# Table entries read four at a time, expert tile pairs transposed three ahead, and row scatters placed earlier in one fused network kernel

### Which function is being tuned?

```python
x = x + attn0(_layernorm(x), ...)    # 8 heads, gamma * out + x
x = x + ffn0(_layernorm(x), ...)     # 64 experts, 6 per token, hidden 96, and a shared expert
x = x + attn1(_layernorm(x), ...)    # table lookup, softmax weights, projection
x = x + ffn1(_layernorm(x), ...)     # 8 experts, 2 per token, hidden 512

# ffn0, x is (2048, 128)
scores = sigmoid(x @ gate_w)
_, topk_idx = top_k(scores + gate_bias, 6)
topk_w = take_along_axis(scores, topk_idx, 1)
topk_w = topk_w / (topk_w.sum(-1, keepdims=True) + 1e-20) * 2.5
mask = zeros((T, 64)).at[arange(T)[:, None], topk_idx].set(topk_w)
def body(acc, expert):
    g, u, d, m = expert
    return acc + (silu(x @ g) * (x @ u)) @ d * m[:, None], None
```

### What does the change do?

Four table entries at a time are read by one call, every second pair on SyncE, ScalarE and TensorE and every fourth tile on GpSimd. The transposed pairs get a third buffer, and TensorE transposes pair i+3 in iteration i. ScalarE starts a tile's load ahead of copying a result out. The scatters of blocks 0 and 2 are placed ahead of norm scales that they stood behind.

```diff
-        XQ = [sb(f"XQ{i}", [P, 2 * P], f32, experts) for i in range(2)]
+        XQ = [sb(f"XQ{i}", [P, 2 * P], f32, experts) for i in range(2)] + [TQ[:, 0:2 * P]]
...
+        def four_loaded(engine, row, n, top):
+
+            at = row * 2 * P + 4 * n
+            loaded = nc.values_load_multi_w_load_instructions(table[0:1, at:at + 4], engines=(engine,), min_val=0, max_val=top)
+            return loaded[1]
...
             def pair_in(i):
 
+                nonlocal blocks
+                if i % 2 == 0:
+                    blocks = four_loaded(mybir.EngineType.SP, 1, i // 2, BLOCKS0)
                 if i >= NXP:
                     sp.wait_ge(sem("pair_turned"), i - NXP + 1)
-                block = sp.value_load(table[0:1, 2 * P + 2 * i:2 * P + 2 * i + 1], min_val=0, max_val=BLOCKS0)
-                sp.dma_start(XP[i % NXP][:, 0, :], slots0_dram[ds(block, 1)].squeeze(0)).then_inc(
+                sp.dma_start(XP[i % NXP][:, 0, :], slots0_dram[ds(blocks[2 * (i % 2)], 1)].squeeze(0)).then_inc(
                     sem(f"xp_loaded{i % NXP}"), 16)
...
             pair_turned(1)
+            pair_turned(2)
             pair_gates(0)
             for i in range(PAIRS0):
-                experts = pair_experts(i)
+                if i % 2 == 0:
+                    experts = four_loaded(mybir.EngineType.PE, 0, i // 2, E0 - 1)
                 if i + 1 < PAIRS0:
                     pair_gates(i + 1)
-                if i + 2 < PAIRS0:
-                    pair_turned(i + 2)
-                pair_down(i, experts)
+                if i + 3 < PAIRS0:
+                    pair_turned(i + 3)
+                pair_down(i, experts[2 * (i % 2):2 * (i % 2) + 2])
...
+                if i + NXP < PAIRS0:
+                    odd_in(i + NXP)
                 if i >= 1:
                     pair_out(i - 1)
-                if i + NXP < PAIRS0:
-                    odd_in(i + NXP)
             pair_out(PAIRS0 - 1)
...
             for j in range(2 * PAIRS0):
-                expert = pool.value_load(table[0:1, j:j + 1], min_val=0, max_val=E0 - 1)
+                if j % 4 == 0:
+                    experts = four_loaded(mybir.EngineType.Pool, 0, j // 4, E0 - 1)
                 if j >= 4:
                     pool.wait_ge(sem("pair_gates"), j // 2 - 1)
-                gp.tensor_copy(WQ[j % 4][:, :], W0GU[:, ds(expert, 1), :].squeeze(1)).then_inc(sem("wq_ready"), 1)
+                gp.tensor_copy(WQ[j % 4][:, :], W0GU[:, ds(experts[j % 4], 1), :].squeeze(1)).then_inc(sem("wq_ready"), 1)
...
+            pool.wait_ge(sem("padded"), 48)
+            chunk_dispatch(0)
             chunk_scale(2 * NC - 3, "moments3", NC - 2)
             chunk_scale(2 * NC - 2, "moments2", NC - 1)
-            pool.wait_ge(sem("padded"), 48)
-            chunk_dispatch(0)
             chunk_dispatch(1)
+            chunk_dispatch(2)
             chunk_scale(2 * NC - 1, "moments3", NC - 1)
-            chunk_dispatch(2)
             chunk_dispatch(3)
...
                 dve.wait_ge(sem("pair_turned"), i + 1)
-                if i >= 2:
-                    dve.wait_ge(sem("pair_gates"), i - 1)
-                v.tensor_copy(XQ[i % 2][:, :], PS[:, (i % 2) * BANK:(i % 2) * BANK + 2 * P]).then_inc(sem("xq_ready"), 1)
+                if i >= 3:
+                    dve.wait_ge(sem("pair_gates"), i - 2)
+                v.tensor_copy(XQ[i % 3][:, :], PS[:, (i % 2) * BANK:(i % 2) * BANK + 2 * P]).then_inc(sem("xq_ready"), 1)
```

More of the change, by code:

```diff
@@ L357, in _ @@
             load(W0D[:, :, :], a["w0d"], "w0d_loaded")
+            blocks = ()
             def pair_in(i):
+                nonlocal blocks
+                if i % 2 == 0:
+                    blocks = four_loaded(mybir.EngineType.SP, 1, i // 2, BLOCKS0)
                 if i >= NXP:
                     sp.wait_ge(sem("pair_turned"), i - NXP + 1)
-                block = sp.value_load(table[0:1, 2 * P + 2 * i:2 * P + 2 * i + 1], min_val=0, max_val=BLOCKS0)
-                sp.dma_start(XP[i % NXP][:, 0, :], slots0_dram[ds(block, 1)].squeeze(0)).then_inc(
+                sp.dma_start(XP[i % NXP][:, 0, :], slots0_dram[ds(blocks[2 * (i % 2)], 1)].squeeze(0)).then_inc(
                     sem(f"xp_loaded{i % NXP}"), 16)
@@ L652, in pair_gates @@
                     w = WQ[(2 * i + k) % 4]
-                    mm(PS[0:H0, (2 + i % 2) * BANK + k * P:(2 + i % 2) * BANK + (k + 1) * P], w[:, 0:H0], XQ[i % 2][:, x],
+                    mm(PS[0:H0, (2 + i % 2) * BANK + k * P:(2 + i % 2) * BANK + (k + 1) * P], w[:, 0:H0], XQ[i % 3][:, x],
                        start=True, stop=True)
-                    last = mm(PS[0:H0, (4 + i % 2) * BANK + k * P:(4 + i % 2) * BANK + (k + 1) * P], w[:, H0:2 * H0], XQ[i % 2][:, x],
+                    last = mm(PS[0:H0, (4 + i % 2) * BANK + k * P:(4 + i % 2) * BANK + (k + 1) * P], w[:, H0:2 * H0], XQ[i % 3][:, x],
                               start=True, stop=True)
                 last.then_inc(sem("pair_gates"), 1)
-            def pair_experts(i):
-                return [pe.value_load(table[0:1, 2 * i + k:2 * i + k + 1], min_val=0, max_val=E0 - 1) for k in range(2)]
             def pair_down(i, experts):
@@ L929, in pair_out @@
                     "p (k d) -> p k d", d=P)).then_inc(sem("yp_ready"), 1)
+            blocks = ()
             def odd_in(i):
+                nonlocal blocks
+                if i % 2 == 0:
+                    blocks = four_loaded(mybir.EngineType.Activation, 1, i // 2, BLOCKS0)
                 if i >= NXP:
                     act.wait_ge(sem("pair_turned"), i - NXP + 1)
-                block = act.value_load(table[0:1, 2 * P + 2 * i + 1:2 * P + 2 * i + 2], min_val=0, max_val=BLOCKS0)
-                act.dma_start(XP[i % NXP][:, 1, :], slots0_dram[ds(block, 1)].squeeze(0)).then_inc(
+                act.dma_start(XP[i % NXP][:, 1, :], slots0_dram[ds(blocks[2 * (i % 2) + 1], 1)].squeeze(0)).then_inc(
                     sem(f"xp_loaded{i % NXP}"), 16)
@@ L1428, in _ @@
             pair_turned_out(1)
+            pair_turned_out(2)
             for i in range(PAIRS0):
@@ L1434, in _ @@
                    ALU.mult).then_inc(sem("pair_hidden"), 1)
-                if i + 2 < PAIRS0:
-                    pair_turned_out(i + 2)
+                if i + 3 < PAIRS0:
+                    pair_turned_out(i + 3)
                 if 2 <= i < 2 + MATCHES:
```

### What did one profiled run look like?

The page is one execution under the profiler, slowest core; times in us unless marked ns, Lnnn a source line. Parts: engine busy times, 40 slices in busy tenths (PEclk is TensorE's granted clock), DMA queues, the critical chain, the costliest instruction groups (busy, mean ns, idle before and its releaser), DMA issues.

```text
span 1133.1 us, 18639 instructions
## 1 busy us (share of the span) xinstructions
PE 755.7 (67%) x5996; PEld 433.0 (38%) x5996; DVE 692.7 (61%) x1389; ACT 440.5 (39%) x570; POOL 393.0 (35%) x505
## 2 busy tenths in 40 slices
PE   4432899988988988726577778701435355369993
PEld 2202222222222222212477777601121223269993
DVE  5788899988998998643155554323363654234442
ACT  1340588767767766601033333300000001045551
POOL 5000000225215324446033333277353515425553
PEclk9755799999999999958799999955565665679997
DMA  4999999999701000051644444311011101113335
GB/s 162 283 276 294 297 388 300 281 305 312 248 1 36 22 1 28 30 123 47 254 122 120 122 119 135 102 51 51 23 37 28 42 19 41 40 32 50 50 49 133
DMA packets 79485, 143.17 MB, mean 126 GB/s; under 512 B 10320, under 2 KB 73136, under 8 KB 77632
## 3 DMA queue, kind: packets, MB, share of 16 engines
q1 hardware_dynamic: 55088, 119.33, 34.9%
q0 software_dynamic: 12784, 17.40, 6.7%
q10 hardware_dynamic: 11520, 5.25, 1.7%
HBM read 116.76 MB, written 101.34 MB: 192 GB/s over the span
## 4 chain that ended last, share of the span: by engine, by line
PE 49%; DVE 26%; issue 7%; another core or an unknown queue 6%; ACT 4%; POOL 4%; DMA 3%; SPq 0%; POOLq 0%; ACTq 0%; DVEq 0%
PE PS L518 9%; PE PS L503 7%; PE PS L825 6%; PE PS L493 5%; PE PS L653 5%; DVE PS L1319 4%; PE PS L655 3%; PE PS L835 3%; DVE XQ L1395 3%; ACT PB L903 3%; DVE X L1448 2%; POOL GB L1110 2%; DVE small L1244 2%; PE PS L641 2%
## 5 line engine op out<-in xcount | busy, mean ns | idle before, releaser
L1319 DVE TENSOR_SCALAR PS<-PS 128x1024 f32<-128x1024 f32 x256 | 303.2, 1227 | 27.6 <-PE PS L493 23.3
L903 ACT ACTIVATE PB<-PS 128x1024 f32<-128x1024 f32 x256 | 259.7, 1023 | 138.9 <-PE PS L503 130.5
L518 PE MATMUL PS<-PB,VS 128*32 128x256 f32 x2048 | 166.0, 396 | 1.7 <-ACT PB L903 1.7
L1076 POOL DMA_INDIRECT slots_scratch<-XN,slot x96 | 93.7, 976 | 75.7 <-ACT PB L903 54.9
L493 PE MATMUL PS<-QS,KP 64*128 64x512 bf16 x512 | 100.8, 391 | 22.2 <-ACT PB L903 17.0
L503 PE MATMUL PS<-QM,KP 64*128 64x512 bf16 x512 | 101.9, 395 | 14.6 <-DVE PS L1319 14.5
L1097 POOL COPY WQ<-W0GU 128x192 f32 x160 | 59.7, 374 | 134.6 <-PE PS L655 106.8
L1110 POOL DMA_INDIRECT GB<-y_scratch,slotc x96 | 91.5, 953 | 36.3 <-issue 28.6
L1395 DVE COPY XQ<-PS 128x256 f32<-128x256 f32 x80 | 34.0, 425 | 95.2 <-PE PS L641 95.2
L653 PE MATMUL PS<-XQ,WQ 128*96 128x128 f32 x320 | 65.8, 288 | 29.9 <-DVE XQ L1395 27.0
L1085 POOL TENSOR_TENSOR X<-X,TQ 128x256 f32<-128x256 f32 x8 | 5.8, 723 | 226.4 <-DVE TQ L1270 226.4
(11 more groups left out here) (264 smaller groups left out, 1203.9 us busy)
## 6 DMA issues: line engine op xcount, KB each, us to landing
y_scratch<-YP SPq DMA_DIRECT2D x80, 128.0 KB, 1.8
slots_scratch<-slots_scratch SPq DMA_DIRECT2D x1, 8768.0 KB
W0GU<-in_w0gu SPq DMA_DIRECT2D x1, 6144.0 KB, 43.9
XP<-slots_scratch SPq DMA_DIRECT2D x80, 64.0 KB, 1.8
XP<-slots_scratch ACTq DMA_DIRECT2D x80, 64.0 KB, 2.0
W1GU<-in_w1gu SPq DMA_DIRECT2D x1, 4096.0 KB, 12.8
W0D<-in_w0d SPq DMA_DIRECT2D x1, 3072.0 KB, 16.5
XG<-slots_scratch SPq DMA_DIRECT2D x39, 68.5 KB
```

Of the source, the lines that this page charges most:

```text
L518: last = mm(PS[32 * j:32 * j + 32, at + q.start:at + q.stop], VS[:, n, g * HG + j, :], PB[u // 2 % 3][:, 2 * (j % 2) + j // 2, q], start=( ...
L903: A(PB[u // 2 % 3][:, 2 * hp:2 * hp + 2, :], pair_banks(u).rearrange("p (j q) -> p j q", j=2), ACT.Exp).then_inc(sem("exp_done"), 1)
L1076: gp.indirect_dma_start(slots0_dram.rearrange("b p d -> (b p) d"), bass.IndirectOffsetOnAxis(ap=slot0[:, t, k:k + 1], axis=0), XN[:, t, 0: ...
L1319: TS_(pair_banks(u), pair_banks(u), 4.0, 0.0, ALU.mult, ALU.max).then_inc(sem("relu_done"), 1)
```

### How long did it take before?

| What | Value |
|---|---|
| Median of 3 runs (lowest to highest) | 1136.12 us (1133.32 to 1140.0) |
| The profiled execution: its time, its span | 1134.88 us, 1133.1 us |
| Span shares: PE, DVE, ACT, POOL | 67%, 61%, 39%, 35% |
| First transpose of the pair loop, last down projection | 560.7 us, 732.6 us |
| GpSimd idle between the last gather and the next norm's scale | 909 to 931 us, 21.11 us |
| First load of the second mixture's tiles issued | 999.06 us |

### What happened to the run time?

Change in run time: +0.91%.

The changed kernel is slower: 1140.63 us (median of 23 runs, 1134.84 to 1147.7) against 1130.64 us for the kernel before in the same measurements, ratio 1.0091 with a 95% interval of 1.007 to 1.0112, about 10 us. The forecast was 1117 us.

What follows compares the result with a forecast made beforehand. The prediction took TensorE to bound the pair loop, with table reads filling its gap. It put 18 us on the loop's 80 pairs and 1 us on the scatters, and forecast 1117 us, range 1105 to 1131.

Steps and rivals of the forecast that it cites:

- The gap: TensorE's idle time before the next gates in the pair loop: 26.1 us over 70 pairs, the most the loop can give.
- a second cause: In the pair loop, VectorE's copy of the transposed pair, ending at 613.89, close behind the table reads in delaying TensorE's gates.
- every second gap goes and the other one shrinks: TensorE's idle time before the gates falls by two thirds to three quarters, 18 us for the 80 pairs.
- a read of four costs about what one or two cost: Condition for the pair loop's gain of 18 us: one read of four table entries costs about one or two present reads.
- GpSimd's waits of 0.36 us: GpSimd's waits for "issue" behind one read, 25.7 us over 72, taken as a sign that TensorE's gap is for reads.
- a gain of 1 us on the last block: Scatters of the last block, written at 984.22 and ended at 994.79: little to gain from moving block 2, 1 us.
- a possible loss of as much on the moved block 0: Block 0's scatters, moved into GpSimd's idle time from 909 on, may slow the lookup's own transfers by as much as 1 us.
- The way to the other side: Read of four costs four, GpSimd or SyncE delay TensorE, scatters delay lookup 3 to 5 us: about 1142 us; slower 0.07.

### Why was the prediction wrong?

The main cause of the loss is TensorE's read of four table entries, eight bounds checks included, in a place where little of it is hidden behind matmuls. Put alone into the kernel before, it made the run 1.0061 times as long (1.0039 to 1.0083). With TensorE's reads alone set back in the changed kernel, the run was level with before, 1.0007 (0.9983 to 1.0031), where the whole change gave 1.0091. The second cause is the moved scatters: alone on the kernel before, 1.0038 (1.0014 to 1.0061). The two add to 1.0099, the whole change but for what the intervals leave open.

Point by point:

- **The gap was rightly named, and so was its size.** The prediction said that the idle time ahead of the gates, 26.1 us in the waits of the kernel before, belongs to the table reads more than to VectorE's copy, and that it is the most that the loop can give. With the copies a pair earlier and two reads a pair, the gap was 0.43 us a pair against 0.47 us: the copy, which the trace's own label named and which the prediction kept as a second cause, held up next to nothing while the reads stood there. With the checks of TensorE's read of four left out, the gap fell to 0.01 us a pair and the loop to 146.3 us, 28.3 us below the kernel before over its 80 pairs.
- **The step that failed is "every second gap goes and the other one shrinks".** The prediction took the gap that shows for the price of the reads and left out how much of a read is hidden. Its premise, that a read of four costs about what one or two cost, came out near two: from 577 to 677 us TensorE's sequencer (the part of the engine that takes in its instructions) spent 1.47 us on the two reads of a pair before and 1.55 us on a read of four (middle values of the trace's records), where a single read took 0.65 us in the run with the two reads apart. The one load fetches four values in 0.33 us, where a load of one takes 0.30 us, but two check instructions stand behind each value, and none of them went: eight took 1.16 us (615.14 to 616.30), some 0.14 us each. So the time spent reading did fall, from 2.9 to 1.55 us for two pairs. But before, all except 0.36 to 0.47 us of the 1.47 us lay behind matmuls; in the changed kernel 1.10 of the 1.56 us stuck out. With the eight checks left out, the read fitted behind the matmuls, the loop fell from 178.9 to 146.3 us and the run to 0.9786 of before (0.9757 to 0.9814).
- **Every second gap did vanish; the other one did not shrink but grew.** The waits went from 0.37 us each, at every pair, to 1.04 us each, at every second pair; in the timeline, two pairs lost 1.10 us where they had lost twice 0.36 to 0.47 us. Before, the product for a down projection was ready 0.93 us ahead of it, and the reads behind that projection in program order started 0.61 us ahead of it, while gates still ran. In the changed kernel the pair without a read runs faster, the next product is ready only 0.14 us ahead of its down projection, and the read behind it starts 0.15 us after it. No run moved the product alone. That placement counts, two runs show: the same two reads and checks a pair left a gap of 0.43 us a pair at one place and 0.21 us at two places (pace 2.17 and 2.00 us a pair), though the whole run gained less, 1.0007 against 0.9969 of before, with intervals that touch.
- **The estimate of a read was too small.** GpSimd's waits of 0.36 us were taken as being of a read's size; they are the part that sticks out. From the start of the instruction ahead, a tile's load on ScalarE starts 0.13 us later when no read stands between (613.03 to 613.16), 1.40 us later with a read of four (614.57 to 615.97), and 0.67 us later with a read of one in the kernel before (611.57 to 612.24). The estimate from these is 0.54 us for a single read with its two checks and 1.27 us for four with eight.
- **On SyncE and ScalarE the change added checks.** Each now reads the entries of both tiles of a pair and uses one, so its checks doubled, from 80 to 160 of each of the two kinds; on ScalarE two pairs cost 1.27 us of reading where they had cost twice 0.54 us. The prediction counted this change as fewer reads. The cost did not bind here: with these reads in place and only TensorE's checks left out, the run was 0.9786 of before.
- **The scatters were sized wrong in both directions.** The prediction put a gain of 1 us on the last block and a possible loss of as much on the moved block 0. The last part did get shorter: from the last block's norm scale ahead of the second mixture to that mixture's first load 22.2 us, against 25.0 us before. But beside block 0's scatters VectorE's combining steps came every 1.40 us instead of every 0.38 us, and with the order alone changed, block 3's norm scale ahead of the lookup came 9 us later and the run was about 4 us slower. GpSimd's idle time was not free: VectorE stalls while GpSimd issues these scatters.
- **The way to the other side named the scatters rightly and the read by the wrong engine and price.** It gave about 1142 us, near the 1140.63 us measured, with 3 to 5 us lost to the scatters. But it let GpSimd or SyncE hold TensorE up with a read of four at the price of four; it was TensorE's own read, at about the price of two, so part of the nearness is luck.

The rest of the change (the third buffer, three pairs ahead, ScalarE's order, the reads on the other engines) was not timed alone. The changed kernel with TensorE's reads set back still holds the slower scatter order and is level with before, so the rest may gain some 0.3%; the intervals don't settle that.

### What carries over to other kernels?

Before reads are merged, look at what is issued for each: here every value brought two check instructions of its own, and a merged load saved none of them. A gap ahead of an engine's work is not the price of what stands in it, only the part that isn't hidden: ask when the merged read would start and what still runs then. A read on the engine that bounds a loop is best placed behind work that is already queued. And idle time of GpSimd is not free for scatters while VectorE, next door, is on the path: compare the pace of its steps with and without them.

### What did the hardware show that I had not expected?

- Eight check instructions on TensorE's sequencer took 1.16 us, more than 1 us at every second pair; without them TensorE kept a pace of 1.79 us a pair, against 1.75 us of matmuls.
- VectorE's combining step (0.35 us) was mostly followed by 1.05 us of idle time for as long as GpSimd issued scatters, with only its own step before it to wait for. "SBUF — State Buffer" of the Trainium skill, section "Who interferes with whom", says that a VectorE instruction with two SBUF inputs contends with a GpSimd instruction that reads SBUF, and that issue order decides who blocks. The trace agrees in part: 1.40 us a step beside the scatters and 0.38 us without, but also 0.38 us a step beside GpSimd's gathers (six steps in 2.28 us), which read their row numbers from on-chip memory too. Why scatters stall VectorE and gathers don't is open. With the scatter order alone changed, a step with a single tensor input (the write of the slots, 0.17 us) came after 5.25 us of idle time; it came after 3.16 us in the kernel before, with no scatter beside it, so that wait is not the scatters' alone.
